# The third score piece of an attention slot ahead of y's turn and the key projection

### Which function is being tuned?

```python
q = einsum('qdh,bcd->bhcq', Q, x) * sq;  k = einsum('qdh,bcd->bhcq', K, x) * sq
v = einsum('vdh,bcd->bhcv', V, x) * sv
att = where(causal, einsum('bhcq,bhCq->bhcC', q, k) / d_query, -inf)
p = softmax(att);  y = einsum('bhcC,bhCv->bhcv', p, v)
z = einsum('dvh,bhcv->bcd', W, y) * (sqrt(d_embed / d_value) / num_heads)
x = layernorm(x + z)
```

### What was edited?

From slot 3 on the program of TensorE calls the third score piece directly behind the second. The turn of y (and of z, where there is one), the bound and the key projection come behind it. Slots 0 to 2 keep their order. ScalarE, VectorE, GpSimd and the DMA queues keep their programs.

```diff
                     scores(s, 1)
+                    if s >= 3:
+                        scores(s, 2)
                     for use in y_uses(s) + z_uses(s):
                         give(use)
                     for use in b_uses(s) + k_uses(s):
                         give(use)
-                    scores(s, 2)
+                    if s < 3:
+                        scores(s, 2)
                     if s == 2:
                         values(0, 0)
```

### Where does the old version spend its time?

One profiled execution on the slowest core, in us unless ns is written; L12 is line 12 of the kernel. 1 busy time (PEld: TensorE's weight loads), 2 busy tenths in 40 slices (PEclk: granted clock), 3 DMA queues, 4 the chain that ended last, 5 costly groups with the idle time before them and its releaser, 6 DMA issues.

```text
span 419.8 us, 11508 instructions
## 1 busy us (share of the span) xinstructions
PE 396.8 (95%) x4308; PEld 304.0 (72%) x4308; DVE 329.5 (78%) x749; ACT 290.3 (69%) x554; POOL 303.1 (72%) x295
## 2 busy tenths in 40 slices
PE   8997999999999999998999999999888999999992
PEld 7765777777776777776777777778677787887881
DVE  1687888888788888788888788888828767887774
ACT  3498787888877888887888888789842444544330
POOL 2268568787776879997589897889993528768582
PEclk9899999999999999999999999999998999999998
DMA  7229866788998799988698887899994223233321
GB/s 176 75 40 174 154 131 129 134 155 166 148 176 139 130 166 161 173 157 165 139 164 163 168 149 155 176 177 183 201 169 141 76 72 84 75 113 90 113 65 50
DMA packets 178710, 57.43 MB, mean 137 GB/s; under 512 B 167040, under 2 KB 174208, under 8 KB 178464
## 3 DMA queue, kind: packets, MB, share of 16 engines
q1 hardware_dynamic: 178512, 56.12, 69.2%
q10 hardware_dynamic: 144, 0.59, 0.6%
HBM read 13.64 MB, written 1.11 MB: 35 GB/s over the span
## 4 chain that ended last, share of the span: by engine, by line
PE 49%; POOL 20%; DVE 10%; issue 8%; DMA 6%; ACT 5%; SPq 1%; POOLq 0%; DVEq 0%; ACTq 0%
PE ps_s L341 14%; PE ps_m L341 12%; POOL ph L488 9%; PE ps_s L1100 8%; DVE top_raw L849 5%; DMA p_t<-ph 3%; POOL ph L475 3%; POOL ph L484 3%; PE ps_z L341 3%; ACT p L645 3%; PE ps_y L1127 2%; PE ps_m L1137 2%; PE ps_y L1129 2%; PE ps_y L1128 2%; DMA k_raw<-in_L_attn_K_dram 2%
## 5 line engine op out<-in xcount | busy, mean ns | idle before, releaser
L488 POOL TENSOR_TENSOR ph<-p,ph 128x896 f16<-128x896 f32 x64 | 121.5, 1899 | 23.6 <-ACT ph L660 18.2
L645 ACT ACTIVATE p<-ps_s,top 128x128 f32<-128x128 f32 (+3 forms) x256 | 117.6, 533 | 28.0 <-DVE top L854 27.7
L849 DVE TENSOR_REDUCE top_raw<-ps_s 128x2 f32<-128x256 f32 (+3 forms) x128 | 102.0, 818 | 24.4 <-PE ps_s L1105 24.1
L1100 PE MATMUL ps_s<-kt,qt 64*128 64x128 f32 (+3 forms) x768 | 90.0, 347 | 2.0 <-ACT p L645 1.1
L1100 PEld LDWEIGHTS ps_s<-kt,qt 64*128 64x128 f32 x768 | 57.2, 185 | 29.2 <-issue 12.4
L752 ACT ACTIVATE qt<-ps_s 128x512 fp32r<-128x512 f32 x64 | 38.2, 598 | 58.0 <-PE ps_s L341 57.9
L1127 PEld LDWEIGHTS ps_y<-v,p_t 128*128 128x128 f16 x640 | 57.2, 97 | 10.9 <-issue 8.0
L1127 PE MATMUL ps_y<-v,p_t 128*128 128x66 f16 x640 | 64.8, 195 | 0.2 <-DMA p_t<-ph 0.2
L1128 PE MATMUL ps_y<-v,p_t 128*128 128x64 f16 x640 | 64.2, 192 | 0.0
L1129 PE MATMUL ps_y<-v,p_t 128*128 128x66 f16 x640 | 64.0, 193 | 0.0
L980 DVE SCALAR_TENSOR_TENSOR kt<-ps_s,qt 128x512 fp32r<-128x512 f32 x64 | 44.0, 688 | 21.0 <-ACT qt L752 18.7
(11 more groups left out here) (162 smaller groups left out, 758.0 us busy)
## 6 DMA issues: line engine op xcount, KB each, us to landing
c_row<-c_rows SPq DMA_DIRECT2D x32, 256.0 KB, 3.2
x_nat<-in_L_attn_x_dram SPq DMA_DIRECT2D x4, 256.0 KB, 3.7
p_t<-ph SPq DMA_TRANSPOSE x64, 5.5
w_raw<-in_L_ffn_W_dram SPq DMA_DIRECT2D x8, 128.0 KB, 2.6
out_dram<-x SPq DMA_DIRECT2D x3, 256.0 KB, 2.5
q_raw<-in_L_attn_Q_dram ACTq DMA_DIRECT2D x1, 512.0 KB, 5.9
k_raw<-in_L_attn_K_dram SPq DMA_DIRECT2D x1, 512.0 KB, 7.4
v_raw<-in_L_attn_V_dram SPq DMA_DIRECT2D x1, 512.0 KB, 5.2
```

The costliest lines, as they stand in the source:

```text
L488: pool.tensor_tensor(ph[:, n % 2, h, 1, cols], p[:, n % 2, h, cols], ph[:, n % 2, h, 0, cols], ALU.subtract).then_inc(lo_23, 1)
L645: nc.scalar.activation(p[:, n % 2, h, Q_AT[q]:Q_AT[q] + w], ps_s[:, (3 * n + k) % 2, h, S_AT[q]:S_AT[q] + w], ACT.Exp, bias=top[:, n % 2, ...
L849: nc.vector.tensor_reduce(top_raw[:, n % 2, q, :, 0], ps_s[:, (3 * n + k) % 2, :, S_AT[q]:S_AT[q] + w], AX.X, ALU.max, negate=True).then_i ...
L1100: nc.tensor.matmul(banks[h][:, S_AT[q]:S_AT[q] + w], qt[rows[h], n % 2, a, q * P:w], kt[rows[h], n % 2, c, 0:w], start=i == 0, stop=False)
```

### What were the times without the change?

| | before |
|---|---|
| time, median of 3 runs | 421.62 us (421.16 to 422.78) |
| profiled execution's time, span | 421.58 us, 419.8 us |
| TensorE matmuls / weight loads busy | 396.8 us (95%) / 304.0 us (72%) |
| VectorE busy | 329.5 us (78%) |
| ScalarE busy | 290.3 us (69%) |
| GpSimd busy | 303.1 us (72%) |
| granted TensorE clock, mean | 0.987 |

### What was expected?

It took each slot's end to be set by a loop through ScalarE and VectorE up to key low; 29 slots x 1.0 us, less a little, gave 421.6 + 27 = 449 us, range 438 to 458.

### What happened to the run time?

New time over old: 1.0259, so slower.

| | before | after |
|---|---|---|
| time, median of 4 runs | 421.39 us (420.61 to 422.78) | 432.12 us (430.75 to 434.87) |
| ratio to before, 95% interval | | 1.0259 (1.0194 to 1.0325) |
| profiled execution's time, span | 421.58, 419.8 us | 430.75, 428.8 us |
| TensorE matmuls busy | 396.8 us (95%) | 391.1 us (91%) |
| VectorE / ScalarE / GpSimd busy | 329.5 / 290.3 / 303.1 us | 327.8 / 291.3 / 303.8 us |

A forecast was written before the change was run, and what follows sets the result against it.

The forecast's parts named there:

- the path that the delay takes: Bank swap to piece 3, y's turn, y high and low, third maxima, key low, next slot's scores: about 1.0 us later.
- this path set the end of a slot before the change already: Slot's end: a loop through ScalarE and VectorE sets it, as the next first scores wait for key low.
- so the next slot begins at about 169.2 and not 168.21: End of the slot: key low slips from 167.19 to 168.2, so a slot grows by about 1.0 us.
- 0.36 us behind key low: Ahead of the next scores: a wait of 0.36 us for key low, cited against the GpSimd rival.
- the delay itself: Key low on VectorE: slips from 167.19 to 168.2 behind y's later turn; a slot grows by about 1.0 us.
- The wait at the bank: TensorE ahead of piece 3: waits some 0.3 us for the first piece's exponentials to free the scores bank.
- the third maxima followed y low: VectorE, program order: y low goes to about 166.14 and the third maxima behind it to 166.85.
- The count of slots: Slots 3 to 31: 29 x 1.0 = 29 us, less a little for slots held longer by other work; 27 us added.
- The rival that GpSimd paces the slots: GpSimd's splitting of p paces slots, a microsecond of slack in the loop: about 421 us; within 0.5%: 0.04.

### Why was the prediction wrong?

The prediction said that the change makes each slot about 1.0 us longer and the kernel 27 us (449 us). The direction was right, and so was the path that the delay takes. The size was not: a quiet slot became 0.50 us longer and the kernel 10.7 us (432.1 us). Nor was it right that this path set the end of a slot before the change already; TensorE's own work did.

Some names: y's turn is the transposes of y on TensorE, whose result ScalarE and VectorE take as y high and y low. Key low is the low part of the next slot's keys; VectorE makes it behind y low and the third maxima, and the next slot's first scores wait for it. A quiet slot is one without extra work.

**Main cause of the slowdown: key low comes 0.79 us later in its slot, because y's turn stands behind the third score piece.** ScalarE takes y high ahead of the second piece's exponentials and VectorE takes y low ahead of the third maxima and key low, whose end the next slot's first scores need. With y's turn behind the third score piece, and that piece bound to the first piece's exponentials through the shared scores bank, all of this became one loop of 8.98 us, where TensorE's own work had set 8.48 us. With y's turn alone put back ahead of the third piece, the kernel took 420.9 us, 0.4% under the kernel before; with y's turn left late but the first exponentials cut short, it took 425.1 us, against 422.8 us for the same cut in the kernel before. TensorE's busy time in the slots hardly changed (235.0 and 233.8 us); its idle time grew by 12.5 us.

Where key low stands gives the slot's length. In the changed kernel it stands 8.25 us into the slot, which takes 8.98 us. In the kernel before, with key low held up on VectorE by 0.81 us and no wait at the bank, it stood 8.26 us into a slot of 9.00 us. Of the 0.79 us, the short exponentials took back 0.41 us (key low at 7.84 us); the other 0.38 us came with y's later turn, and behind the 0.30 us of room described next only 0.09 us of it showed in a slot.

**The step that failed: "so the next slot begins at about 169.2 and not 168.21".** It passed the whole delay of key low on to the next slot. Key low had room before. In the kernel before it ended at 167.19 + 0.68 = 167.87 and the next scores began at 168.21, because TensorE was still in the value projection. The timeline of before shows it:

```profile
167.42 0.86 PE L341 MATMUL ps_m<-wv,xt 128*128 128x512 f32 x3
...
168.21 0.55 PE L1100 MATMUL ps_s<-kt,qt 64*128 64x128 f32 x6
```

The value projection runs to 168.28 and the matmul row after it has no idle time. After the change the first scores begin 0.05 us behind the end of key low (171.69 against 171.64); of the 0.34 us before, 0.29 us was room. The prediction leaned on the weight loader's row, which says 0.36 us behind key low, and took it for a wait of the slot; it was idle time of the loader while matmuls were running. Holding key low up by 0.40 and 0.81 us in the kernel before made quiet slots 0.10 and 0.51 us longer where GpSimd didn't disturb the delay: 0.30 us of room.

**The other part of the size: the delay itself was set at 1.0 us and came out at 0.79 us.** Key low stood 167.19 - 159.73 = 7.46 us into its slot before and 170.96 - 162.71 = 8.25 us after. The wait at the bank was 0.20 us rather than 0.3, and the third maxima followed y low after 0.61 us instead of 0.71 us, since their scores were there already. 0.79 less 0.30 of room is 0.49 us, the 0.50 us measured.

**The count of slots: too full by a little.** The slots did not grow alike: the eleven that took 8.9 us or more before grew by 0.19 us on average, the sixteen shorter ones by 0.58 us. Over the 27 slots from the fifth on the growth was 11.3 us, 0.42 us each. The prediction took off 2 us for this; with 0.50 us a slot, 27 slots would have made 13.5 us.

**The rival that GpSimd paces the slots** and the change costs nothing was rightly held unlikely: the slots grew. But the argument against it was the same 0.36 us of the weight loader, which is no wait of the slot, so there was luck in it. Idle time of the engines would have told: over the 27 slots of before GpSimd was idle for 47.5 us (239.1 less 191.6 busy), TensorE for 4.1 us.

### What carries over to other kernels?

Before a delay is multiplied by a count of stages, ask what ended last at the end of the stage: subtract the room between the moment an operand is ready and the start of its reader, and take the matmul row for it, not the row of the weight loader. When one engine's order is changed, walk the orders of the others: what they take in program order ahead of the thing wanted delays it, even if its own input has come sooner. And work that stood between a bank's reader and its next writer may have been covering a wait, so it isn't free to move away.

### What did the runs show of the hardware?

A small VectorE operation with two inputs in SBUF can be stalled by GpSimd: a pair of 128x128 multiplications, put ahead of key low in the kernel before, took 0.48 us alone and 1.85 us beside a GpSimd subtraction and cast that ran from 159.82 to 162.09, and it ended just behind them. The Trainium skill, in "SBUF — State Buffer", section "SBUF: two separate sides", says that a VectorE operation with two SBUF inputs and a GpSimd operation that reads SBUF take a shared port pair as an exclusive lock, and that the one that comes later is held for the whole of the other; the trace agrees with the hold (1.85 against 0.48 us). The kernel's own VectorE operations in this place, y low and key low, have one of their two inputs in PSUM and took 0.68 to 0.69 us whether GpSimd was busy or not.
